# Running sums over tokens: f32 products against a triangle, or two fp32r products of a split operand

## The diff under test

Behind each weighted tile VectorE makes two fp32r tiles: a copy, which rounds, and the tile less that copy. The triangle and the square of ones are copied to fp32r once. Each f32 product of a running sum becomes two fp32r products, one with either part, and TensorE waits for the split instead of for the weighted tile.

```diff
+    WQ2 = [sb(f"a_weighted_q_{x}", [P, TPB, D], F32R) for x in ("hi", "lo")]
+    KW2 = [sb(f"a_weighted_k_{x}", [P, TPB, D], F32R) for x in ("hi", "lo")]
+    onesR = sb("ones_r", [P, P], F32R)
+    triR = sb("tri_r", [P, P], F32R)
...
             def running_sum(n, use, src):
                 b, j = n // TPB, n % TPB
                 bank = sum_bank(n, use)
-                for i in range(j):
-                    nc.tensor.matmul(ps[:, bank, 0:D], ones, src[:, i, :], start=(i == 0), stop=False)
-                return nc.tensor.matmul(ps[:, bank, 0:D], tri, src[:, j, :], start=(j == 0), stop=True)
+                for i in range(j + 1):
+                    for x in range(2):
+                        last = nc.tensor.matmul(ps[:, bank, 0:D], (onesR if i < j else triR)[:], src[x][:, i, :], start=((i, x) == (0, 0)), stop=((i, x) == (j, 1)))
+                return last
 
             def query_sum(n):
-                pe.wait_ge(g["wq_done"], START + n + 1)
+                if n == 0:
+                    pe.wait_ge(g["tris_set"], START + 2)
+                pe.wait_ge(g["wq_split"], START + n + 1)
...
-                running_sum(n, 0, WQ).then_inc(g["cum1_mm"], 1)
+                running_sum(n, 0, WQ2).then_inc(g["cum1_mm"], 1)
 
             def key_sum(n):
-                pe.wait_ge(g["kw_done"], START + n + 1)
+                pe.wait_ge(g["kw_split"], START + n + 1)
...
-                running_sum(n, 2, KW).then_inc(g["cum2_mm"], 1)
+                running_sum(n, 2, KW2).then_inc(g["cum2_mm"], 1)
...
                 nc.vector.scalar_tensor_tensor(out=WQ[:, j, :], in0=E1[:, j, :], scalar=RC[:, 0, j:j + 1], in1=ps[:, B_QA[n % 2], 0:D], op0=ALU.mult, op1=ALU.mult).then_inc(g["wq_done"], 1)
+                dve.wait_ge(g["wq_done"], START + n + 1)
+                ch.link(nc.vector.tensor_copy(WQ2[0][:, j, :], WQ[:, j, :]))
+                nc.vector.tensor_tensor(out=WQ2[1][:, j, :], in0=WQ[:, j, :], in1=WQ2[0][:, j, :].bitcast(F32), op=ALU.subtract).then_inc(g["wq_split"], 1)
...
                 nc.vector.scalar_tensor_tensor(out=KW[:, j, :], in0=E2[:, j, :], scalar=RC[:, 1, j:j + 1], in1=Mx[:, j, :], op0=ALU.mult, op1=ALU.mult).then_inc(g["kw_done"], 1)
+                dve.wait_ge(g["kw_done"], START + n + 1)
+                ch.link(nc.vector.tensor_copy(KW2[0][:, j, :], KW[:, j, :]))
+                nc.vector.tensor_tensor(out=KW2[1][:, j, :], in0=KW[:, j, :], in1=KW2[0][:, j, :].bitcast(F32), op=ALU.subtract).then_inc(g["kw_split"], 1)
...
+            nc.vector.tensor_copy(onesR[:], ones).then_inc(g["tris_set"], 1)
+            nc.vector.tensor_copy(triR[:], tri).then_inc(g["tris_set"], 1)
```

More of the change, by code:

```diff
@@ L1296, in mid_phase @@
                  "avar_done", "arstd_done", "shift1_done", "u_done", "u_tr", "gt_done", "qa_mm", "kv_mm", "max1_done", "exp1_done", "keys_done",
-                 "wq_done", "cum1_mm", "m_done", "m_tr", "mt_done", "klog_mm", "max2_done", "exp2_done", "kw_done", "cum2_mm", "tm_done", "attn_out",
+                 "wq_done", "wq_split", "kw_split", "tris_set", "cum1_mm", "m_done", "m_tr", "mt_done", "klog_mm", "max2_done", "exp2_done", "kw_done", "cum2_mm", "tm_done", "attn_out",
                  "var3_done", "rstd3_done", "shift3_done", "x_done", "x_tr", "rt_done", "logit_mm", "picks_done", "gap_done", "gap_exp",
```

## What the kernel has to compute

```python
h = _layernorm(hidden_states, gamma, beta)
query = h @ Wq + bq
keys = h @ Wk + bk
values = h @ Wv + bv
scaling = jnp.arange(1, S + 1, dtype=h.dtype).reshape(1, S, 1)
query_weight = jax.nn.softmax((query @ Wqa + bqa) * inv_sqrt_d, axis=-1)
pooled_query = jnp.cumsum(query_weight * query, axis=1) / scaling
mixed_keys = pooled_query * keys
keys_weight = jax.nn.softmax((mixed_keys @ Wka + bka) * inv_sqrt_d, axis=-1)
pooled_keys = jnp.cumsum(keys_weight * mixed_keys, axis=1) / scaling
return pooled_keys * values
```

## Baseline

| | |
|---|---|
| median of 3 runs | 1388.15 us (1383.97 to 1389.78) |
| the profiled execution | 1386.27 us, span 1384.5 us |
| TensorE matmul busy | 1229.9 us, 89% |
| VectorE busy | 730.0 us, 53% |
| ScalarE busy | 513.9 us, 37% |
| granted TensorE clock, mean | 0.938 |
| running sums, first and last record | 723.5 us and 954.7 us |

### Profiler output for the unedited kernel

How to read it: one execution, slowest core, us unless ns; L and a number is a source line. 1 busy time by engine, 2 the same in 40 slices (tenths; PEclk the granted TensorE clock), 3 DMA queues, 4 the chain that set the end, 5 groups by cost and what they waited for, 6 DMA issues and landing times.

```text
span 1384.5 us, 19460 instructions
## 1 busy us (share of the span) xinstructions
PE 1229.9 (89%) x7230; PEld 860.3 (62%) x7230; DVE 730.0 (53%) x1848; ACT 513.9 (37%) x1135; POOL 264.0 (19%) x256
## 2 busy tenths in 40 slices
PE   6888789999999999999989988976389999999993
PEld 4655445555556564646735544444279999999993
DVE  3776654646565555656424555554245464645540
ACT  1113224343343434343324444422246354544530
POOL 3200010101011111101110022213203232323232
PEclk9889579999999999999989999986599999999997
DMA  4054000003000300000070011101333434344422
GB/s 100 16 172 121 1 1 1 1 1 111 1 1 1 111 1 1 1 1 1 1 296 12 12 35 35 50 35 58 86 94 68 111 70 110 70 111 77 91 23 25
DMA packets 57597, 73.26 MB, mean 53 GB/s; under 512 B 11296, under 2 KB 51488, under 8 KB 56992
## 3 DMA queue, kind: packets, MB, share of 16 engines
q1 hardware_dynamic: 43984, 56.37, 13.5%
q0 software_dynamic: 11904, 15.31, 6.5%
q10 hardware_dynamic: 1616, 0.34, 0.1%
HBM read 46.48 MB, written 25.52 MB: 52 GB/s over the span
## 4 chain that ended last, share of the span: by engine, by line
PE 38%; DVE 4%; issue 3%; DMA 2%; POOL 2%; ACT 1%; POOLq 0%; SPq 0%; DVEq 0%; ACTq 0%
PE banks L2018 13%; PE banks L2003 11%; PE banks L1471 6%; PE banks L1520 2%; POOL dispatched L1420 2%; PE banks L1478 1%; PE banks L1479 1%; PE banks L1469 1%; PE banks L1989 1%; DMA out<-shared,token_of 1%; PE banks L1549 1%; DMA w_raw<-in_L_ffn_c_fc 0%; PE banks L1508 0%; DMA dispatched<-x_norm,scatter_at 0%; PE banks L1533 0%
## 5 line engine op out<-in xcount | busy, mean ns | idle before, releaser
L1978 POOL DMA_INDIRECT out<-shared,token_of x64 | 105.8, 1653 | 289.8 <-DMA out<-shared,token_of 198.9
L1106 DVE TENSOR_REDUCE neg_max<-banks 128x8 f32<-128x1024 f32 x64 | 78.2, 1222 | 133.8 <-PE banks L729 129.6
L2018 PE MATMUL banks<-w_proj_hi,gelu_hi 128*120 128x256 f32 x512 | 144.2, 282 | 1.4 <-DVE shared L2067 1.4
L2018 PE MATMUL banks<-w_proj_hi,gelu_lo 128*120 128x256 f32 x512 | 143.2, 280 | 0.0
L2018 PE MATMUL banks<-w_proj_lo,gelu_hi 128*120 128x256 f32 x512 | 142.8, 279 | 0.0
L2053 ACT ACTIVATE hidden<-banks 128x480 f32<-128x480 f32 x128 | 71.5, 559 | 167.2 <-issue 159.2
L2101 DVE TENSOR_TENSOR gelu_lo<-hidden,gelu_hi 128x480 fp32r<-128x480 f32 x128 | 84.3, 659 | 88.4 <-ACT gelu_hi L2055 88.4
L1001 ACT ACTIVATE probsT<-banks 128x512 f32<-128x512 f32 x128 | 69.5, 595 | 154.0 <-PE banks L755 154.0
L827 PE MATMUL banks<-h1T,w 128*128 128x512 f32 x224 | 103.9, 606 | 3.9 <-ACT h1T L1005 3.4
L838 PE MATMUL banks<-w,ff1T 128*128 128x256 f32 x448 | 106.2, 385 | 0.0
L2003 PE MATMUL banks<-x_expertT_hi,w_fc_hi 128*128 128x480 f32 x256 | 98.5, 385 | 5.4 <-issue 5.4
(11 more groups left out here) (261 smaller groups left out, 2284.6 us busy)
## 6 DMA issues: line engine op xcount, KB each, us to landing
w<-in_L_txt_W SPq DMA_DIRECT2D x8, 1024.0 KB, 8.5
w_raw<-in_L_ffn_c_fc SPq DMA_DIRECT2D x8, 1024.0 KB, 6.7
w_raw<-in_L_ffn_c_proj SPq DMA_DIRECT2D x8, 1024.0 KB, 7.8
dispatched<-zero_rows SPq DMA_DIRECT2D x4, 1950.0 KB, 17.8
shared<-dispatched SPq DMA_DIRECT2D x16, 487.5 KB, 4.6
out<-hidden SPq DMA_DIRECT2D x24, 128.0 KB, 1.8
tok_x<-in_x SPq DMA_DIRECT2D x8, 256.0 KB, 3.5
w_qkv<-in_L_txt_Wq SPq DMA_DIRECT2D x4, 256.0 KB, 3.6
```

The source lines that it names most:

```text
L1106: ch.link(nc.vector.tensor_reduce(out=NM[:], in_=ps[:, BA:BA + 2, :].rearrange("p b (i l) -> p (b i) l", i=4), op=ALU.max, axis=AX.X, nega ...
L1978: pool.indirect_dma_start(out=s["acc"], out_offset=bass.IndirectOffsetOnAxis(ap=TI[:, n % RING, t:t + 1], axis=0), in_=YO[:, n % 2, t, :], ...
L2018: last = nc.tensor.matmul(ps[0:CT, 5 + t % 2, 0:D], GH[x][:, h, m, t * CT:(t + 1) * CT], PJ[e % 2][y][:, m, :], start=((m, x, y) == (0, 0, ...
```

## Forecast, written ahead of the run

TensorE sets the round's length except where VectorE's routing work precedes the attention's last addition. Ordinary rounds 3 us, routing 6 us, last round and start 2 us: 11 us on 1388 us, predicting 1398 us, range 1384 to 1408.

## On the chip

| | before | after |
|---|---|---|
| median | 1386.68 us (4 runs) | 1403.64 us (1401.78 to 1407.45, 4 runs) |
| span of the profiled execution | 1384.5 us | 1400.5 us |
| first product of the experts starts | 993.8 us | 1011.7 us |

The account below looks back on a forecast made before the run.

Parts of the forecast that it names:

- What TensorE saves: Running sums: 96 f32 products of 0.44 us become fp32r pairs of 0.24 us, 19 us of TensorE in all.
- The strongest way to the other side: Copy far shorter than subtraction, splits fit under the projections, TensorE keeps most of 19 us: near 1375 us; faster 0.14.
- What a split costs: Behind each of 48 weighted tiles on VectorE: copy and subtraction, 0.8 us with waits, 38 us in all.
- Which splits are on the path: Four splits, 3.2 us, between last row maximum and first addition, against 1.43 us of slack; query half only balances.
- The ordinary rounds: Last addition begins near 770.6 instead of 769.9 us; each round about 0.7 us longer, four 3 us.
- The rounds with routing and the end: TensorE's wait grows: 3.2 plus 0.8 less about 2, 2 us each, 6 us; last round and start 2 us.

## Afterwards

### Why the prediction was right on the direction, and short by the clock

The attention works one sequence per round; in three of the rounds VectorE also works through the router's logits, which are the rounds with routing, and the others are called ordinary. The main cause of the measured outcome, 1403.64 us against 1386.68 us: between the last row maximum of the keys and the first addition VectorE got four splits, 3.16 us, where an ordinary round had 1.43 us to spare. TensorE's third key sum waits for that addition, so the time saved on the products became a wait: TensorE waited 29.5 us for the attention's additions instead of 11.2 us. With the splits made and the sums left in f32 the kernel took 1406.89 us against 1387.78 us beside it, so VectorE's splits alone lose as much. That the two losses are so near each other is chance: the fp32r products give some of it back, 0.7 to 0.9 us in an ordinary round, and the clock takes about as much again in all. With unread products in TensorE's new gaps, which kept the clock up, the changed kernel took 1401.05 us against 1406.57 us beside it: this second part, TensorE's clock falling behind the new gaps, is 5.5 us of the loss.

In an ordinary round of 27.37 us the parts came apart like this:

| ordinary round | no splits | with splits |
|---|---|---|
| f32 products | 27.37 us | 28.97 to 28.99 us |
| fp32r products, clock at full level | 26.30 us | 28.10 to 28.32 us |
| fp32r products, clock falls | - | 29.76 to 30.83 us |

**What TensorE saves: right for a product.** The prediction took 0.44 us for an f32 product and 0.24 us for two of the new kind, 19 us of TensorE in all. The new products start 0.12 us apart (770.48, 770.60 us and on). With no splits made, the rounded part added twice, the kernel took 1374.64 us, 13 us less, and an ordinary round only 1.07 us less, not 2.4 us. The strongest way to the other side, splits that fit under the projections and 1375 us, did not come true: the splits did not fit.

**What a split costs: right.** It was put at 0.8 us and took 0.79 us, though made up differently: the copy took 0.29 us, the subtraction 0.43 us, where the copy had been put at almost as much as the subtraction. The Trainium skill, "VectorE: DVE Perf Modes", section "The perf-mode tier table", has a `tensor_copy` of fp32 in SBUF at twice the rate and a `tensor_tensor` at the single one; this trace agrees in the order, with 0.29 and 0.43 us for 256 columns, though the copy is not down to half.

**Which splits are on the path: right.** The prediction had the four splits between the last row maximum and the first addition make the loss, and the query half balance. With the query half alone split the kernel took 1388.81 us, ratio 1.0016 (0.9999 to 1.0034). The keys' half alone was not measured.

**The ordinary rounds: mis-sized, and this step made the number short.** The prediction gave each 0.7 us, 3 us for four. The first did grow by 0.73 us, and with TensorE's gaps filled by unread products all grew by 0.95 us. But the four together grew by 9.96 us, because in three of them the projection behind the gap ran at the 1.2 GHz level: four records took 3.66 to 3.78 us instead of 1.98 us, the first of them at a granted clock of 0.66 in that stretch, against 1.00 before. What came ahead of the fall was a round in which TensorE had less to do and stood 1.75 us before the third key sum and 0.7 us before the projection; the second of these gaps was there before the change as well. The prediction used the low clock only for the rounds that already had it, and did not ask what a new gap does to the full one. The Trainium skill, "TensorE: Matmul & The Clock Gate", section "Part 1: The HAM clock gate", says that a hardware block sets the clock by how busy the engine has been recently; these rows agree, and so do the rounds that go back to 28.3 us when the gap is filled.

**The rounds with routing and the end: right in size, in part by luck.** 6 us were forecast for three rounds with routing, 2 us each; they grew by 2.34, 2.82 and -0.29 us. In the first of them the third key sum starts 2.36 us later in its round, which is the three key splits, and the query split adds 0.79 us. But the faster key sum at the low clock gave 1.3 us, where the prediction took off 2 us for the sums. And the next projection cost 2.0 us more at the low clock, a term that it did not have, while a wait of 1.34 us for the mixed tiles vanished. With the clock held up by unread products the three rounds were no shorter (109.72 us instead of 109.64 us in all), so the fall of the clock cost time in the ordinary rounds alone. Start and end were put at 2 us; the start came 0.4 us later, the end of the stage took 2.6 us more, and the experts' phase, which nobody changed, was 1.9 us shorter.

Put together, 11 us were forecast and 17 us measured; the range held the time. With the clock kept up the loss was 11.9 and 15.5 us in two comparisons. What stays open: why the clock did not fall in the first ordinary round of one execution of the changed kernel, with the same gap of 1.75 us, while it fell in the other three and in all four of another execution.

### What to carry to other kernels

When work moves from the busiest engine to another, sum the new work between the two events that this engine waits on (here from the last row maximum to the first addition), and compare it with the idle time that the other engine has just there, not with its busy share over the span: VectorE was 53% busy and still had only 1.43 us at that point. Splitting an operand costs little where the split fits into slack, as for the query tiles alone, which broke even (1388.81 us against 1387.78 us); next to a buffer hand-over (a PSUM bank that must be read before the next sum) it turns into a wait. Splits that share one slack have to be summed first. And price a new gap on TensorE twice: for itself, and for what the next long product costs if the clock falls.

### What the runs showed of the hardware that was not expected

- A gap of 1.75 us in front of the third key sum, in rounds with the shorter products, came ahead of a fall of the granted clock in seven of eight ordinary rounds of two executions, and with the gap filled it fell in none of eight: 3.66 to 3.78 us for four f32 records of 512 columns at the lower level against 1.98 us. A gap of 1.38 us with the longer f32 sums around it left the clock at full level in all four ordinary rounds of one execution, and so did the shorter products without the new gap, with no splits made.
- Useless products can pay for themselves: 3 in each ordinary round and 16 in each with routing made the changed kernel 5.5 us faster (1406.57 to 1401.05 us). The rounds with routing did not get shorter by theirs.
- A projection at the low clock costs nothing where a wait follows that it can run into: two rounds with routing, with the splits made and the sums in f32, took 38.33 and 38.34 us with the projection at 1.98 and at 3.71 us.
